# Column transform of a spectral convolution in four 64x64 parts of the TensorE array

## The edit

Each product of the column transform with a 128x128 constant becomes four products with 64 rows (one image, `q`), 64 weight columns (`h`, two of the four frequencies) and 64 moving columns (one diagonal block of the constant). The two images of a pair write to different PSUM banks; the halves xx of a step lie side by side in both banks. So an operand reads from both banks and waits for the whole step (`f2_done` counts steps). The order of images in the operand becomes q-major, and the statistics that scale it are permuted the same way; `fc` then takes its columns from two blocks of 64 instead of one of 128, each to its own half of the output partitions. `small` and `aggp` become one tensor of two banks, `f2(3)` runs in one piece between mix(0) and mix(1), and `mix` waits for both operands of its step.

```
--- before.py
+++ after.py
@@ -202,8 +202,8 @@
         scale_row = prm[:, P_SCALE_ROW:P_SCALE_ROW + 32]
         scale_in = sb("scale_in", 32)
         slot = [ctx.enter_context(nc.psum_tensor(f"slot{i}", [128, 1024], F32)) for i in range(SLOTS)]
-        small = ctx.enter_context(nc.psum_tensor("small", [128, 512], F32))
-        aggp = ctx.enter_context(nc.psum_tensor("aggp", [128, 512], F32))
+        last_two = ctx.enter_context(nc.psum_tensor("last_two", [128, 1024], F32))
+        small, aggp = last_two[:, 0:512], last_two[:, 512:1024]
         stat_bank = aggp, small
 
 
@@ -278,15 +278,13 @@
                     pe.wait_ge(s, v)
             return slot[slot_of[user]]
 
-        def f2_bank(k, xx):
-
-            if k == 3:
-                return (aggp, small)[xx][:]
-            return slot[slot_of["f2", k]][:, 512 * xx:512 * xx + 512]
+        def f2_banks(k):
+
+            return last_two if k == 3 else slot[slot_of["f2", k]]
 
         def mixed_part(ml, xx, nls=slice(0, 8)):
 
-            ps = slot[slot_of["mix", ml]][:, 512 * xx:512 * xx + 512] if nls.start == 0 else aggp[:]
+            ps = slot[slot_of["mix", ml]][:, 512 * xx:512 * xx + 512] if nls.start == 0 else aggp
             return mixed[:, nls, :, 4 * xx + ml, :], ps.rearrange("p (nl b g) -> p nl b g", nl=8, b=B)[:, nls]
 
         def turned(n, half, kk):
@@ -646,15 +644,15 @@
             chain(nc.vector.tensor_tensor(tmp1, mean1, mean1, ALU.mult))
             nc.vector.tensor_tensor(var1, msq1, tmp1, ALU.subtract).then_inc(var_ready, 1)
             v.wait_ge(std_ready, 1)
-            chain(nc.vector.reciprocal(rstd1, std1))
+            chain(nc.vector.reciprocal(rstd1.rearrange("p (q s) -> p q s", q=2), std1.rearrange("p (s q) -> p q s", q=2)))
 
 
             def operand(n):
 
                 k, xx = divmod(n, 2)
-                z = f2_bank(k, xx).rearrange("p (b r n) -> p n b r", r=2, b=B)
+                z = f2_banks(k)[:].rearrange("p (b x r n) -> p x n b r", r=2, x=2, b=B)[:, xx]
                 rstd = rstd1.unsqueeze(1).unsqueeze(3).broadcast_to([128, M1, B, 2])
-                v.wait_ge(f2_done, n + 1)
+                v.wait_ge(f2_done, k + 1)
                 nc.vector.tensor_tensor(zn[n], z, rstd, ALU.mult).then_inc(zn_ready, 1)
                 if k >= 2:
                     v.wait_ge(bd_zero, k + 1)
@@ -663,7 +661,9 @@
                     ins = nc.vector.tensor_tensor(bd[k][ps, g, xx], z[ps], rstd[ps], ALU.mult)
                 if n == 0:
                     chain(ins)
-                    chain(nc.vector.scalar_tensor_tensor(out=dc1, in0=mean1, scalar=float(NPIX), in1=rstd1,
+                    chain(nc.vector.scalar_tensor_tensor(out=dc1.rearrange("p (q s) -> p q s", q=2),
+                                                         in0=mean1.rearrange("p (s q) -> p q s", q=2), scalar=float(NPIX),
+                                                         in1=rstd1.rearrange("p (q s) -> p q s", q=2),
                                                          op0=ALU.mult, op1=ALU.mult))
 
                     dc = bd[0][0:32, 0, 0, 0, :, 0]
@@ -902,22 +902,26 @@
 
             def f2_part(k, xx, s):
 
-                ps = f2_bank(k, xx)
+                ps = f2_banks(k)
                 ml = 4 * xx + k
                 for z in range(2):
-                    f = 32 * z + 4 * ml
-                    last = pe.matmul(ps[:, 128 * s:128 * s + 128], y_rows[:, s, f:f + 4, :].rearrange("w g c -> w (g c)"),
-                                     const(f"fwd_w{z}"), start=z == 0, stop=z == 1)
-                if s == 3:
+                    for q in range(2):
+                        rows, at = slice(64 * q, 64 * q + 64), 512 * q + 128 * s + 64 * xx
+                        for h in range(2):
+                            f = 32 * z + 4 * ml + 2 * h
+                            last = pe.matmul(ps[64 * h:64 * h + 64, at:at + 64],
+                                             y_rows[rows, s, f:f + 2, :].rearrange("w g c -> w (g c)"),
+                                             const(f"fwd_w{z}")[rows, rows], start=z == 0, stop=z == 1)
+                if (xx, s) == (1, 3):
                     last.then_inc(f2_done, 1)
 
-            def f2(k, *halves):
+            def f2(k):
 
                 if k == 2:
                     take_slot(pe, ("f2", k))
-                for xx in halves or (0, 1):
-                    if k == 3:
-                        pe.wait_ge(stat_read, 1 + xx)
+                if k == 3:
+                    pe.wait_ge(stat_read, 2)
+                for xx in range(2):
                     for s in range(4):
                         f2_part(k, xx, s)
 
@@ -934,7 +938,7 @@
                 if xx == 0:
                     take_slot(pe, ("mix", ml))
                     pe.wait_ge(modes_in[ml], 64)
-                pe.wait_ge(bd_ready, 2 * ml + xx + 1)
+                pe.wait_ge(bd_ready, 2 * ml + 2)
                 pe.wait_ge(bd_act, 2 * ml + xx + 1)
                 for nl in range(8):
                     to, col = (aggp, 64 * nl) if (ml, xx) == (3, 1) and nl >= 4 else (ps, 512 * xx + 64 * nl)
@@ -953,10 +957,11 @@
                 for half in range(2):
                     for kk in range(2):
                         for x in range(2):
-                            bb, c0 = 2 * g + x, 512 * half + 256 * kk + 128 * x
-                            last = pe.matmul(ps[:, c0:c0 + 128],
-                                             mixed[:, 2 * (k0 + kk) + half, 2 * bb:2 * bb + 2].rearrange("p b m g -> p (b m g)"),
-                                             fc_diag[:], start=True, stop=True)
+                            c0 = 512 * half + 256 * kk + 128 * x
+                            for q in range(2):
+                                last = pe.matmul(ps[64 * q:64 * q + 64, c0:c0 + 128],
+                                                 mixed[:, 2 * (k0 + kk) + half, 4 * q + 2 * g + x].rearrange("p m g -> p (m g)"),
+                                                 fc_diag[:], start=True, stop=True)
                     last.then_inc(fc_done, 1)
 
             def i1(k):
@@ -1071,16 +1076,14 @@
             pair(0, 2)
             sums(1)
             pair(0, 3)
-            for s in range(4):
-                pair(1, s)
+            f2(1)
             f2(2)
             mix(0, 0)
             mix(0, 1)
-            f2(3, 0)
+            f2(3)
             mix(1, 0)
             mix(1, 1)
             mix(2, 0)
-            f2(3, 1)
             mix(2, 1)
             mix(3, 0)
             mix(3, 1)
```

## What the kernel has to compute

```
x      = x + L0(group_norm(x));  x = x + L1(group_norm(x))
L0(v): x_ft = rfftn(v, axes=(-2, -1))                    # rows, then columns
       blk  = einsum('bimn,hiomn->bhomn', x_ft[:, :, :32, :32], weight)   # mode mixing
       xr   = irfftn(blk padded to the full spectrum)
       return einsum('bchw,oc->bohw', xr, fc_w) + fc_b
L1(v): per-image 3x3 kernels, an attention-weighted sum of 16 kernels given by DFT weights;
       3x3 convolution of each image with its own kernel
group_norm with 32 groups of 32 channels: each channel of each image is normalised by itself.
```

## Baseline

| what | value |
|---|---|
| time, median of 3 runs | 135.95 us (134.97 to 136.24) |
| span of the profiled execution | 133.3 us |
| PE busy | 120.8 us (91%), 1608 instructions |
| PEld busy | 95.2 us (71%), 1608 instructions |
| DVE busy | 88.2 us (66%), 195 instructions |
| ACT busy | 70.8 us (53%), 143 instructions |
| POOL busy | 55.3 us (41%), 46 instructions |
| chain that ended last | PE 88%, DVE 4%, issue 3%, DMA 2% |

### One profiled run, no edit

How to read it: one execution, slowest core, us unless ns; L and a number is a source line. 1 busy time by engine, 2 the same in 40 slices (tenths; PEclk the granted TensorE clock), 3 DMA queues, 4 the chain that set the end, 5 groups by cost and what they waited for, 6 DMA issues and landing times.

```text
span 133.3 us, 3890 instructions
## 1 busy us (share of the span) xinstructions
PE 120.8 (91%) x1608; PEld 95.2 (71%) x1608; DVE 88.2 (66%) x195; ACT 70.8 (53%) x143; POOL 55.3 (41%) x46
## 2 busy tenths in 40 slices
PE   0799999999999899999999959969999999999950
PEld 0799999999999789999999859953332524344530
DVE  0089798599996835534577686999965799733240
ACT  0589657378963546333177645836998349402200
POOL 7995000049999999999602910512500000000000
PEclk9999999999999999999999999999999999999997
DMA  3999999990000059990007979779989988594567
GB/s 113 267 304 406 409 404 403 407 377 11 5 5 10 0 184 257 420 391 21 0 0 152 170 145 188 188 176 176 210 165 183 205 191 191 121 203 108 117 139 148
DMA packets 41809, 25.24 MB, mean 189 GB/s; under 512 B 34752, under 2 KB 35008, under 8 KB 41792
## 3 DMA queue, kind: packets, MB, share of 16 engines
q1 hardware_dynamic: 40704, 24.73, 67.2%
q10 hardware_dynamic: 1088, 0.26, 1.1%
HBM read 14.50 MB, written 4.19 MB: 140 GB/s over the span
## 4 chain that ended last, share of the span: by engine, by line
PE 88%; DVE 4%; issue 3%; DMA 2%; SPq 0%; DVEq 0%
PE slot L1055 27%; PE slot L888 12%; PE slot L968 11%; PE slot L983 9%; PE slot L909 8%; PE slot L943 7%; PE slot L957 6%; PE aggp L1013 3%; DMA x_buf<-x_cols 2%; PE aggp L909 1%; PE small L909 1%; DVE kern L787 1%; PE small L994 1%; DVE conv_w L806 1%; PE small L1005 0%
## 5 line engine op out<-in xcount | busy, mean ns | idle before, releaser
L1055 PE MATMUL slot<-w_buf,conv_w 128*32 128x512 f32 (+1 forms) x136 | 30.3, 577 | 0.0
L1055 PE MATMUL slot<-y_buf,conv_w 128*32 128x512 f32 (+1 forms) x136 | 30.0, 578 | 0.0
L888 PE MATMUL slot<-cst,x_buf 128*128 128x128 f32 x128 | 17.1, 298 | 4.2 <-DMA x_buf<-x_cols 4.2
L1055 PEld LDWEIGHTS slot<-w_buf,conv_w 128*32 128x32 f32 x136 | 11.0, 109 | 13.4 <-issue 13.0
L888 PEld LDWEIGHTS slot<-cst,x_buf 128*128 128x128 f32 x128 | 16.6, 214 | 4.2 <-issue 4.2
L450 POOL TENSOR_TENSOR x_buf<-y_buf 128x1024 f32<-128x1024 f32 x4 | 9.6, 2414 | 19.9 <-DVE y_buf L716 19.9
L828 DVE TENSOR_TENSOR bd_buf<-slot,q_buf 128x512 f32<-128x512 f32 (+1 forms) x17 | 10.8, 663 | 9.1 <-PE slot L1055 8.3
L983 PE MATMUL slot<-cst,t_buf 128*128 128x128 f32 x128 | 15.5, 278 | 1.4 <-issue 1.4
L983 PEld LDWEIGHTS slot<-cst,t_buf 128*128 128x128 f32 x128 | 14.7, 192 | 2.0 <-issue 1.8
L621 DVE TENSOR_REDUCE row_sq<-q_buf 128x16 f32<-128x1024 f32 (+1 forms) x9 | 9.8, 1094 | 7.5 <-ACT q_buf L467 7.3
L968 PE MATMUL slot<-cst,r_buf 128*64 128x128 f32 x256 | 14.6, 274 | 0.0
(11 more groups left out here) (125 smaller groups left out, 222.3 us busy)
## 6 DMA issues: line engine op xcount, KB each, us to landing
x_buf<-x_cols SPq DMA_DIRECT2D x16, 256.0 KB, 6.1
w_buf<-w_modes SPq DMA_DIRECT2D x16, 256.0 KB, 8.4
x_buf<-x_rows SPq DMA_DIRECT2D x8, 512.0 KB, 7.7
w_buf<-y_buf SPq DMA_DIRECT2D x16, 256.0 KB, 5.5
out<-bd_buf SPq DMA_DIRECT2D x28, 128.0 KB, 2.8
t_buf<-dft_w SPq DMA_DIRECT2D x4, 288.0 KB, 9.2
t_buf<-x_buf SPq DMA_DIRECT2D x8, 128.0 KB, 2.9
r_buf<-x_buf SPq DMA_DIRECT2D x8, 128.0 KB, 3.7
```

The source lines that it names most:

```text
L888: last = pe.matmul(ps[:, col:col + 128], x_part(k)[:, 4 * j + i].rearrange("p q w -> p (q w)"), const("fwd_h"), start=True, stop=True)
L1055: last = pe.matmul(ps[32 * j:32 * j + 32, 32 * u0:32 * u1], cw[r][:, b, k, :], src, start=(k == terms[0][0]), stop=(k == terms[-1][0]))
```

## Measured

Slower: a run takes 2.6% more time than it did.

The changed kernel took 138.69 us (median of 4 runs, 138.15 to 139.72) against 135.46 us for the kernel before on the same chip: ratio 1.0264, 95% interval 1.0179 to 1.0349. It is slower, by about 3.2 us. The profiled execution took 138.15 us, span 136.4 us.

What follows compares the result with a forecast made beforehand. TensorE was taken to bound the stretch up to the mixing, VectorE to have little idle time from the statistics on. The copy before the next stage 0.6 to 1.4 us sooner, likeliest 1.2, gave 134.7 us, range 133.4 to 137.0.

Steps and rivals of the forecast that it cites:

- The cost of one product: Column transform: eight instructions on four overlapping 64x64 parts cost about 150 ns, in place of two of 112 ns (225 ns).
- The field-channel product `fc`: In `fc`: instructions of 55 ns instead of 112 for twice as many, so no change in time.
- the sum over the products: Column transform: the 128 old instructions, 14.3 us, fall to about 9.6 us; little of these 4.7 us on the path.
- one hole of 0.97 us: VectorE's chain of operands and mixing copies: its wait for the last transform quarter, which the new order closes.
- The new order: Last operand ends 1.6 us earlier, at 43.2 us; both last mixing halves wait for it, 2.4 us instead of 1.2.
- the stall of 0.46 us: Last mixing: a short stall of TensorE that may also go, part of the likeliest 1.2 us; no separate size given.
- The gain ahead of the statistics: Two row pairs ahead of the statistics save about 0.3 us each, so the statistics come about 0.6 us earlier.
- The way to slower that was named: Transform: weight loads don't overlap, eight instructions over 280 ns, some 4 us more, about 138 us; slower by over 1%: 0.17.

## Review

### Why the prediction was wrong

The forecast was 134.7 us against 135.95 us, faster by 1.2 us; measured were 138.69 against 135.46 us.

**The cost of one product was right.** Eight instructions on four 64x64 parts were put at 150 ns in place of 225 ns; they took 155 ns (32 in 0.62 us). The field-channel product `fc` was expected unchanged and took 7.21 us for 128 instructions instead of 7.38 us for 64. TensorE's busy time did fall, from 120.8 to 116.0 us.

**The step that failed is the sum over the products.** 512 instructions at 19 ns were counted as 9.6 us, as if TensorE could go on at that pace. It did not: in the changed kernel it stands still for 0.97 to 1.25 us after each 128 or so matmuls with their weight loads, in the transform and in the mixing alike, and no such stretch of 256 instructions took less than 3.34 us from its start to the start of the next. The transform's piece behind the statistics took 7.4 us instead of 8.1 us, not the 5.6 us of 288 x 19.4 ns.

**Main cause: the number of instructions, not their form and not the order.** With the kernel before unchanged but for its column transform cut into four times as many instructions (TensorE busy for 120.9 us instead of 120.8 us, same order, 128-row parts) the time rose from 135.07 to 139.31 us, ratio 1.0327, and the untouched mixing got five stops of 0.64 to 1.62 us. With the old order put back into the changed kernel the stops stayed and nothing was gained (139.13 us). With half of the transform's instructions left out of the changed kernel it took 132.63 us, but there some 5.0 us of TensorE's busy time go with them. The Trainium skill, "Advanced Engine Details and Errata", section ISA Cache, states that a line of the engines' instruction cache is 16 KB, 256 instructions. The trace agrees on the size: the instruction queue moved 0.26 MB in 16 packets, 16 KB each, against 13 before, and the stops come after 256 instructions. The loading sets the rhythm: in the changed kernel a packet moves 1.0 to 1.2 us after a stretch begins, and the next stretch begins 2.3 to 2.7 us after the packet, five times in a row between 33.3 and 47.4 us, when the core's DMA moved nothing but instructions. That TensorE stands still for its next 256 instructions is read from this rhythm and from the runs; what makes up the 2.3 us behind a packet no run here shows.

**How the stops reached the end.** The prediction saw rightly that VectorE is nearly full from the statistics on with its operands (the scalings of the column results) and copies, but for one hole of 0.97 us. TensorE was full there too in the kernel before, without a break from 24.98 to 45.27 us, and the prediction took for granted that it would now be ahead of VectorE. With the stops it was not: VectorE waited 1.11 us for the last step of the transform, then 1.59 and 0.40 us for results of the mixing, 3.1 us in place of 0.97 us, and mix(3), the last step of the mixing, behind the last operand cost 0.95 us more. Together 2.99 us between the first operand and `fc`, nearly all of the measured 3.2 us. There was little to win in this stretch: with half of the transform's products left out it still took 19.72 us, against 20.41 us in the kernel before and 23.40 us in the changed one.

**The order was undervalued as well.** The new order was booked as closing a hole at the price of 1.2 us. The forecast's own terms left less than the 1.2 us it took off: the last operand 1.6 us earlier and 1.2 us more of mixing behind it make 0.4 us, or 0.8 us with the stall of 0.46 us gone. In the kernel before, with its transform in 128x128 products, the new order alone cost 3.1 us (138.17 us): f2(3), the last step of the transform, takes 3.8 us in one piece and delays the operand of its first half, TensorE pauses 1.10 us for the operand of its second half, and after the pauses mix(3) ran at a granted clock down to 0.50, 1.2 in place of 2.4 GHz, 3.56 us for 128 instructions instead of 2.41 us. In the changed kernel this cost does not come on top: its order back or not, the time is the same within the measurement (139.13 and 138.69 us), and the stops stand in the mixing either way. With half of the transform's products left out the order made no difference that the runs resolve (132.63 us with the new one, 133.57 us with the old).

**The gain ahead of the statistics was too high.** Two row pairs (four column products each, done between steps of the row transform) were to bring 0.3 us each. They were 0.27 us shorter, but the next 16 instructions of the row transform took 1.98 to 2.00 us behind a pair, against 1.79 us in the kernel before, where the pair has their form: some 0.2 us each is given back. From the end of the first 64 row instructions to the first operand the two profiles differ by 0.14 us (13.18 and 13.04 us), not 0.6 us. The Trainium skill, "TensorEngine Tiling (Array Packing)", section Key Properties, states that a change of the tiling mode drains the engine; the trace agrees, with these 0.2 us.

**The way to slower that was named did not happen.** It had the weight loads of the four parts not overlapping, eight instructions above 280 ns, and about 138 us. The time came near, by another cause; they overlapped. The profile before did hold the sign: "issue" of 0.46 us in its chain at 45.27 us, in the mixing, after some 128 matmul instructions without a break.

Left open: why the first part of the row transform, which the change does not touch, ended 1.2 us later in the changed kernel's profile than in that of before, and 0.6 us later in the kernel with the order alone. Of the 1.2 us, 0.7 us is a later start of the first product (4.95 us instead of 4.24 us), behind an input transfer of 3.62 us instead of 2.90 us.

### What to carry to other kernels

When a change makes products smaller and more numerous, count instructions beside array time: here 128 float32 matmul instructions with their weight loads never took less than 3.34 us in a dense stretch, 26 ns each, and the kernel before, which mixes short ones with ones of 112 ns, had one stop of 0.46 us. "issue" ahead of a matmul, at a fixed count of instructions and in whatever stage, is the sign to look for. And before a new order is booked as free, ask which engine it makes wait if the faster stage is not as fast as hoped: the order alone, put into the kernel before, cost 3.1 us, as much as the whole change.

### What the runs showed of the hardware that was not expected

- In the three kernels with all 512 transform instructions, stops of TensorE of 0.64 to 1.8 us about every 256 instructions in the stages whose matmuls take under 20 ns, ending 2.2 to 2.8 us after a 16 KB packet of the instruction queue wherever no other transfer hides it; none in the transform where it runs 57 ns an instruction, and one of 0.09 us where it runs 28 ns.
- A 64-row, 128-column product with 64 moving columns took 57 ns an instruction, so that the two row halves of a product (4 x 57 ns) took as long as the whole product with 128 moving columns (2 x 112 ns), while four 64x64 parts took 19.4 ns an instruction.
- The granted clock varies from execution to execution: the four of the changed kernel had mean granted clocks of 1.0, 0.996, 0.988 and 0.975 and took 138.15, 138.46, 138.93 and 139.72 us, though the profiled one, with all its stops, kept 1.00 throughout. With the order alone in the kernel before, the granted clock of a stretch of 2 us fell to 0.50 behind pauses of 1.53 and 1.10 us.
